# The last causal attention of a decoder on one core: two heads abreast with turned probabilities, or four abreast with keys-by-queries scores

## What was changed

The stage gets a class of its own, NarrowSelf. It takes four heads (a quad) at a time, one on each group of 32 rows, eight quads over both batches with no break between them. The scores are computed twice: queries by keys for VectorE to find the maxima, and, once the negated maxima are turned and added to the masked queries as a further row, keys by queries with the maximum already subtracted, so that the exponentials come out in the layout that weighs the values. Above the diagonal these are set to 0 by GpSimd, which multiplies the bits, taken as integers, by a 0/1 triangle. Columns of ones beside the values give the sums. The maxima, the turns of maxima and the ends of a batch share a ring of three banks. Moved too: the reciprocal and the curves of the next stage's taps are called earlier in the experts before, and the zeroing of the values goes from VectorE to GpSimd, inside the taps. The old class keeps only the wide case. Names shared by the two narrow classes change.

```diff
+class NarrowSelf:
+    SLOTS = (0, 2, 1, 3)
+    SPARE = (24, 24, 24, 0)
+    WINDOW = (48, 0, 64, 16)
+    QUADS, STEPS = 4 * B, 3
+    PARTS = {"a": (0, 1), "b": (2,), "c": (3,)}
+    KEYS = (((0, 0),), ((1, 0), (3, 384)), ((2, 0),))
...
+    def ring(self, key):
+        return self.c.bank[4 if key == ("end", B - 1) else self.places[key] % 3]
+    def probs(self, g):
+        return (self.c.probs if g % 2 == 0 else self.c.hidden)
+    def wait_free(self, pe, key):
+        k = self.places[key] - 3
+        if k >= 0:
+            if self.places.get(("end", 0)) == k:
+                pe.wait_ge(self.c.x_ready, 2 * self.index + 3)
+            else:
+                pe.wait_ge(*self.ring_taken.at(self.taken[k]))
...
+        def scores(n, part):
+            if n >= self.QUADS:
+                return
+            b = n // 4
+            if part == "a":
+                pe.wait_ge(*self.q_slots_ready.at(n + 1))
+                pe.wait_ge(*self.k_spare_ready.at(2 * b + self.version(n) + 1))
+            for i in range(4):
+                self.wait_free(pe, (part, n, i))
+                if n == 0 and part == "a" and i == 2:
+                    pe.wait_ge(*self.v_taken.at(2))
+                group = slice(32 * i, 32 * i + 32)
+                for qt in self.PARTS[part]:
+                    at = P if qt == 1 else 0
+                    last = c.mm(self.ring((part, n, i))[:, at:at + (qt + 1) * P],
+                                self.q_slots[group, n % 4, qt * P:(qt + 1) * P],
+                                self.k_spare[group, self.version(n), b * S:b * S + (qt + 1) * P])
+                last.then_inc(self.ring_filled.semaphore, 1)
+        def turn_peaks(n):
+            if n >= self.QUADS:
+                return
+            self.wait_free(pe, ("turn", n))
+            self.wait_taken(pe, ("c", n, 3))
+            for t in range(TT):
+                last = c.nc.tensor.transpose(self.ring(("turn", n))[:, t * P:(t + 1) * P],
+                                             self.peaks_of(n)[:, t * P:(t + 1) * P], c.const("ident"))
+            last.then_inc(self.ring_filled.semaphore, 1)
+        def shifted(n, step):
+            b, g = n // 4, self.STEPS * n + step
+            if step == 0:
+                self.wait_taken(pe, ("turn", n))
+            if g == 0:
+                pe.wait_ge(*self.v_taken.at(4))
+                pe.wait_ge(*self.q_taken.at(2))
+                pe.wait_ge(*self.k_spare_ready.at(4))
+            for i in range(4):
+                if g:
+                    pe.wait_ge(*self.probs_ready.at(4 * (g - 1) + i + 1))
+                group = slice(32 * i, 32 * i + 32)
+                for t, at in self.KEYS[step]:
+                    last = c.mm(c.bank[3 + i][:, at:at + S - t * P],
+                                self.k_spare[group, self.version(n), b * S + t * P:b * S + (t + 1) * P],
+                                self.q_slots[group, n % 4, t * P:S])
+                last.then_inc(self.shifted_ready.semaphore, 1)
+        def weigh(n, step):
+            b, g = n // 4, self.STEPS * n + step
+            pe.wait_ge(self.probs_cut, g + 1)
+            if step == 0 and n % 2 == 0:
+                pe.wait_ge(*self.out_taken.at(n // 2))
+            for t, at in self.KEYS[step]:
+                for i in range(4):
+                    window = 96 * i + self.WINDOW[self.slot(n)]
+                    last = c.mm(c.bank[7][32 * i:32 * i + 32, t * P:S], self.v[:, b * TT + t, window:window + 32],
+                                self.probs(g)[:, i, at:at + S - t * P], start=(step == 0 and n % 2 == 0), stop=False)
+            last.then_inc(self.weighted.semaphore, 1)
...
+        scores(0, "a")
+        scores(0, "b")
+        scores(0, "c")
+        scores(1, "a")
+        turn_peaks(0)
+        scores(1, "b")
+        for n in range(self.QUADS):
+            shifted(n, 0)
+            scores(n + 1, "c")
+            if n:
+                weigh(n - 1, 2)
+            turn_peaks(n + 1)
+            shifted(n, 1)
+            scores(n + 2, "a")
+            if n == 4:
+                turn_sums(0, 1)
+            if n == 5:
+                project(0)
+            weigh(n, 0)
+            scores(n + 2, "b")
+            if n == 2:
+                turn_sums(0, 0)
+            if n == 4:
+                spread(0)
+            if n == 6:
+                turn_sums(1, 0)
+            shifted(n, 2)
+            weigh(n, 1)
+        weigh(self.QUADS - 1, 2)
+        turn_sums(1, 1)
+        spread(1)
+        project(1)
+    def scalar(self, act):
...
+        def exps(n, step):
+            g = self.STEPS * n + step
+            width = sum(S - t * P for t, _ in self.KEYS[step])
+            for i in range(4):
+                act.wait_ge(*self.shifted_ready.at(4 * g + i + 1))
+                if i == 0 and g >= 2:
+                    act.wait_ge(*self.weighted.at(g - 1))
+                c.nc.scalar.activation(self.probs(g)[:, i, 0:width], c.bank[3 + i][:, 0:width],
+                                       ACT.Exp).then_inc(self.probs_ready.semaphore, 1)
...
+        for n in range(self.QUADS):
+            exps(n, 0)
+            if n and n % 2 == 0:
+                take_out(n - 1)
+            exps(n, 1)
+            if n + 3 < self.QUADS:
+                queries(n + 3)
+            exps(n, 2)
+        take_out(self.QUADS - 1)
+    def fill(self, pool):
+        v = self.c.nc.gpsimd
+        pool.wait_ge(self.c.x_ready, 2 * STAGES.index("l2f") + 2)
+        v.memset(self.v, 0.0).then_inc(self.filled.semaphore, 1)
+        for peaks in self.peaks:
...
+    def pool(self, pool):
+        c = self.c
+        for n in range(self.QUADS):
+            for step in range(self.STEPS):
+                g = self.STEPS * n + step
+                pool.wait_ge(*self.probs_ready.at(4 * g + 4))
+                for _, at in self.KEYS[step]:
+                    first = self.probs(g)[:, :, at:at + P].bitcast(U32)
+                    kept = c.const("kept_keys").bitcast(U32).unsqueeze(1).broadcast_to([P, 4, P])
+                    last = c.nc.gpsimd.tensor_tensor(first, first, kept, ALU.mult)
+                last.then_inc(self.probs_cut, 1)
...
+        def maxima(n, part):
+            if n >= self.QUADS:
+                return
+            for i in range(4):
+                key = (part, n, i)
+                self.wait_filled(dve, key)
+                for qt in self.PARTS[part]:
+                    at, width = P if qt == 1 else 0, (qt + 1) * P
+                    column = qt * P + 32 * i + self.SPARE[self.slot(n)]
+                    last = v.tensor_tensor_reduce(self.scratch[:, self.places[key] % 4, at:at + width], self.ring(key)[:, at:at + width],
+                                                  self.mask[:, S - width:S], -1.0, 3e38, ALU.add, ALU.min,
+                                                  self.peaks_of(n)[:, column:column + 1])
+                last.then_inc(self.ring_taken.semaphore, 1)
+        def shift_queries(n):
+            if n >= self.QUADS:
+                return
+            self.wait_filled(dve, ("turn", n))
+            queries = self.q_slots[:, n % 4, :]
+            v.tensor_tensor(queries, queries, self.ring(("turn", n))[:, :], ALU.add).then_inc(self.ring_taken.semaphore, 1)
...
+        take_queries(0)
+        take_values(0)
+        take_queries(1)
+        take_values(1)
+        maxima(0, "a")
+        maxima(0, "b")
+        maxima(0, "c")
+        maxima(1, "a")
+        shift_queries(0)
+        maxima(1, "b")
+        for n in range(self.QUADS):
+            maxima(n + 1, "c")
+            shift_queries(n + 1)
+            maxima(n + 2, "a")
...
+            maxima(n + 2, "b")
...
                                  c.bank[4 + k % 2][0:w, :]).then_inc(self.linear_taken, 1)
-            if beside and k == self.early + 2:
+            if beside and k == self.early - 2:
...
-            if beside and k == self.early + 10:
+            if beside and k == 6:
                 beside(dve)
...
+        beside(pool)
         pool.wait_ge(self.curves_ready, 3)
 
...
-        l3a = CausalAttention(c, ln, 9, "l3a", 8)
+        l3a = NarrowSelf(c, ln, 9, "l3a")
...
-            l3x.taps.pool(pool)
-            l3a.heads.pool(pool)
+            l3x.taps.pool(pool, l3a.fill)
+            l3a.pool(pool)
...
-            l3a.pad_values(dve)
...
+        "kept_rows": i[:, None] % 32 != np.array([24, 0]), "kept_keys": (i[:, None] <= i[None, :]).astype(np.uint32).view(np.float32),
```

More of the change, by code:

```diff
@@ L82, with __init__, at @@
 STAGES = list(PARAMS)
+class Since:
+    def __init__(self, semaphore, before):
+        self.semaphore, self.before = semaphore, before
+    def at(self, count):
+        return self.semaphore, self.before + count
 class Core:
@@ L165, in counted, with since @@
         return before
+    def since(self, name):
+        return Since(self.shared(name), self.used.get(name, 0))
     def const(self, name, rows=P):
@@ L502, in sum_column @@
```

(121 more changed lines are left out.)

203 lines of the change are left out of this document (187 added, 16 removed).

## The computation

```python
def _L3_attn_ref(query, key, value, in_proj_weight, out_proj_weight):
...
    projected = jnp.einsum('bte,fe->btf', query, in_proj_weight)
    packed = projected.reshape(B, T, 3, H, D).transpose(0, 3, 2, 1, 4)
    q, k, v = (packed[:, :, 0], packed[:, :, 1], packed[:, :, 2])
    q = q / jnp.sqrt(jnp.asarray(D, dtype=q.dtype))
    attention = jnp.einsum('bhtd,bhkd->bhtk', q, k)
...
    mask = jnp.where(qpos - kpos >= 0, 0.0, NEG_INF).astype(attention.dtype)
    attention = attention + mask[None, None]
    activation = jax.nn.softmax(attention, axis=-1)
    x = jnp.einsum('bhtk,bhkd->bhtd', activation, v)
    x = x.transpose(0, 2, 1, 3).reshape(B, T, E)
    out = jnp.einsum('bte,fe->btf', x, out_proj_weight)
    return out
...
    x = x + _L3_attn_ref(_layernorm(x, axis=-1), L3_attn_key, L3_attn_value, L3_attn_in_proj_weight, L3_attn_out_proj_weight)
```

## Where the time went without the edit

| what | us |
|---|---|
| time, median of 3 runs (lowest, highest) | 1552.75 (1552.28, 1559.77) |
| profiled execution, its own time | 1556.43 |
| its span in the profile | 1554.6 |
| TensorE busy in the span | 1418.6 (91%) |
| VectorE, ScalarE, GpSimd busy in the span | 809.2, 566.5, 245.7 |
| last causal attention, first projection (1077.79) to end of the last sum into x (1238.50) | 160.7 |
| TensorE busy in 1100 to 1160 and 1170 to 1230, of 60 each | 56.77, 59.46 |
| VectorE busy there | 36.44, 34.80 |
| ScalarE busy there | 39.37, 40.82 |

### Its profile

One profiled execution on the slowest core, in us unless ns is written; L12 is line 12 of the kernel. 1 busy time (PEld: TensorE's weight loads), 2 busy tenths in 40 slices (PEclk: granted clock), 3 DMA queues, 4 the chain that ended last, 5 costly groups with the idle time before them and its releaser, 6 DMA issues.

```text
span 1554.6 us, 19584 instructions
## 1 busy us (share of the span) xinstructions
PE 1418.6 (91%) x7060; PEld 808.3 (52%) x7060; DVE 809.2 (52%) x2145; ACT 566.5 (36%) x1433; POOL 245.7 (16%) x283
## 2 busy tenths in 40 slices
PE   7999999799978999999899789998989983789999
PEld 5754444488834444556365425444656662445443
DVE  4743333646544633567675536435655589533433
ACT  3453222134514422156164144333756522003333
POOL 0232000325400400000001001289500012000000
PEclk9999999899977999999999678999998976787999
DMA  6001100100000010100000000100200001000010
GB/s 248 1 1 41 41 21 1 43 1 1 1 1 1 15 43 15 41 1 2 0 2 1 0 1 1 41 27 1 109 1 1 1 2 48 0 0 1 27 41 14
DMA packets 8271, 32.63 MB, mean 21 GB/s; under 512 B 1296, under 2 KB 2416, under 8 KB 7536
## 3 DMA queue, kind: packets, MB, share of 16 engines
q1 hardware_dynamic: 8176, 31.38, 5.6%
HBM read 30.59 MB, written 0.52 MB: 20 GB/s over the span
## 4 chain that ended last, share of the span: by engine, by line
PE 84%; DVE 7%; issue 6%; ACT 2%; POOL 2%; DMA 0%; POOLq 0%; SPq 0%; DVEq 0%; ACTq 0%
PE bank L198 74%; PE bank L542 6%; DVE arena L1693 1%; PE bank L731 1%; PE bank L1547 1%; PE bank L570 1%; POOL arena L1102 1%; POOL arena L2478 1%; POOL probs L2482 0%; DVE arena L360 0%; ACT hidden L600 0%; PE bank L1584 0%; DVE probs L641 0%; DMA early_params<-in_params_l0a 0%; ACT hidden L1640 0%
## 5 line engine op out<-in xcount | busy, mean ns | idle before, releaser
L198 PE MATMUL bank<-arena 128*128 128x96 f32 (+16 forms) x1724 | 289.9, 409 | 70.4 <-DVE arena L1693 21.2
L2036 DVE TENSOR_TENSOR arena<-arena,bank 128x512 f32<-128x512 f32 (+1 forms) x240 | 160.5, 686 | 288.6 <-PE bank L198 171.1
L198 PE MATMUL bank<-h,expert_weights 128*128 128x512 f32 (+1 forms) x536 | 264.5, 598 | 0.0
L198 PEld LDWEIGHTS bank<-arena 128*128 128x128 f32 (+6 forms) x1724 | 158.4, 180 | 153.8 <-issue 51.6
L198 PE MATMUL bank<-arena,expert_weights 128*128 128x512 f32 (+1 forms) x480 | 237.7, 592 | 0.2 <-DVE arena L2036 0.2
L198 PEld LDWEIGHTS bank<-h,expert_weights 128*128 128x128 f32 (+1 forms) x536 | 101.0, 190 | 125.4 <-issue 122.3
L198 PEld LDWEIGHTS bank<-arena,expert_weights 128*128 128x128 f32 (+1 forms) x480 | 91.0, 190 | 109.5 <-issue 96.0
L1925 ACT ACTIVATE arena<-bank 128x512 f32<-128x512 f32 (+1 forms) x112 | 66.8, 596 | 198.1 <-PE bank L198 198.1
L600 ACT ACTIVATE probs<-probs,peaks 128x128 f32<-128x128 f32 (+3 forms) x128 | 70.5, 552 | 109.7 <-DVE peaks L641 109.2
L198 PE MATMUL bank<-turned_probs,arena 128*64 128x128 f32 (+3 forms) x1024 | 90.3, 282 | 0.6 <-DVE turned_probs L765 0.4
L198 PE MATMUL bank<-scaled_h,expert_weights 128*128 128x512 f32 x168 | 85.8, 592 | 0.0
(11 more groups left out here) (304 smaller groups left out, 2025.0 us busy)
## 6 DMA issues: line engine op xcount, KB each, us to landing
expert_weights<-in_l0f_experts SPq DMA_DIRECT2D x8, 768.0 KB, 4.3
expert_weights<-in_l1f_experts SPq DMA_DIRECT2D x8, 544.0 KB, 3.6
expert_weights<-in_l2f_experts SPq DMA_DIRECT2D x8, 512.0 KB, 3.5
early_params<-in_dft SPq DMA_DIRECT2D x2, 2048.0 KB, 10.3
expert_weights<-in_l3f_experts SPq DMA_DIRECT2D x8, 512.0 KB, 3.7
early_params<-in_params_l2a SPq DMA_DIRECT2D x1, 2061.5 KB, 11.0
params_l3x<-in_params_l3x SPq DMA_DIRECT2D x1, 1288.5 KB, 13.5
early_params<-in_params_l0x SPq DMA_DIRECT2D x1, 1024.5 KB, 7.3
```

What stands on the lines that cost most here:

```text
L198: return self.nc.tensor.matmul(out, lhsT, rhs, start=start, stop=stop, skip_group_check=True)
L2036: v.tensor_tensor(self.slot(k), self.slot(k), other, ALU.mult).then_inc(self.hidden_ready, 1)
```

## Measured

Change in run time: -1.6%.

The changed kernel takes 1526.26 us (median; lowest 1525.45) against 1552.51 us before: 26.3 us less, a ratio of 0.9844 with a 95% interval of 0.981 to 0.9878. Measured once more beside other kernels, it came to 0.983 (0.9799 to 0.9861).

What follows compares the result with a forecast made beforehand. VectorE was taken to replace TensorE as pace-setter, with holes making a quad 12.5 us. Eight quads (100 us), start (16) and tail (9) gave a stage of 125 instead of 161 us: kernel 1517 us, range 1500 to 1540.

Steps and rivals of the forecast that it cites:

- the turns of the probabilities: Changed stage, TensorE: transposes of probabilities removed, 1.35 us for eight and 20 per pair, about 3.2 of 8.2 us.
- the second pass of scores: Changed stage, TensorE: added scores, four heads abreast; three passes of 1280 columns a head, 3 x 2.65 = 8.0 us a quad.
- VectorE set the pace: Changed stage: VectorE takes over from TensorE, by width about 8 us a quad, plus 0.7 us for shifted queries.
- gave TensorE 8.7 too: Changed stage: TensorE needs 8.0 us a quad for three passes, plus 0.7 us of turned maxima.
- the quad with holes: Changed stage: ring of three banks and the wait for turned maxima leave holes; a quad put at 12.5 us.
- Eight quads at 12.5: Changed stage: all eight quads over both batches together take 100 us.
- A start of 16 us and a tail of 9: Ends of the changed stage: longer start, all maxima of the first quad, adds 16 us; the tail adds 9.
- without a restart: Between the two batches of the changed stage: the second batch no longer restarts; no separate size given.
- GpSimd's cut: Changed stage: GpSimd, 1.27 us a product of 512 elements and four a quad, fits underneath the other engines' work.
- The other side: Clock stays low, integer product costs twice the float: 18 us a quad, stage 174, kernel 1566; slower given 0.07.
- forecast to lose 36 us: Whole changed stage: 125 us instead of 161, 36 us less, giving a kernel of 1517 us.

## Afterwards

### Why the prediction was right, and where its sum was not

The forecast was 1517 us, within 1500 to 1540, faster; the time measured was 1526.3 us. The main cause of the gain is the one forecast: the turns of the probabilities, 20 for a pair of heads, are gone, and the second pass of scores that replaces them is cheap because four heads (a quad) run abreast. At full clock two pairs of heads took 16.4 us and the quad takes 13.53; the stage fell from 160.7 to 138.6 us. That abreast carries it was shown by taking all heads' scores from one group of 32 rows: 1743.5 us, slower than before the change. Half of its quad's 40.81 us came with the lower level of the clock (granted 0.50); scaled to full clock the quad would still take 20.4 us, an estimate, more than the two pairs before. What the turns alone were worth no run separates; by the row of the kernel before, 1.35 us for eight, 20 are 3.4 us a pair (the forecast said about 3.2). Abreast agrees with the Trainium skill, "TensorEngine Tiling (Array Packing)", section Theoretical Speedup, which gives up to four times for a dimension of at most 32; here the scores of four heads over 512 columns take 1.14 us together and those of one head alone 1.12.

- The forecast let VectorE set the pace with 8.7 us a quad, gave TensorE 8.7 too, and put the quad with holes at 12.5 us: this is the step that failed. VectorE's work was a little less (7.70 measured; the row it was taken from, 0.69 us for 512 columns, gives 7.6 unrounded). TensorE's was more: 11.18 us. The forecast counted the scores for the maxima as four abreast, like the other two passes. But they are written to a ring of three banks, so of every four heads the last waits for VectorE, and two times in three it then runs alone. With some 2.5 us more work, which is read from the rows and not from a run of its own, and 2.35 us of waits, a quad takes 13.53 us. With other work put in those waits, and nothing but TensorE's order changed, it took 12.00 us and the kernel 0.971 to 0.973 of the one before, instead of 0.984; that shows the waits as a cause. The 12.5 came nearer than its parts by luck: 3.8 us of holes on 8.7 us of work were forecast, and 2.35 on 11.18 measured.
- Eight quads at 12.5, 100 us: measured 115.6 (1093.76 to 1209.40). Seven took 14.2 on average: the lower level shows in the first two and the seventh (granted 0.50, 0.87 and 0.89), and one held the end of the first batch (15.1); the last took 16.4.
- A start of 16 us and a tail of 9: measured 17.3 (1076.48 to 1093.76) and 5.7. The second batch does run on without a restart.
- GpSimd's cut (the product that sets the triangle above the diagonal to 0) was forecast to fit underneath the rest: right for steady quads. It took 1.09 us for 512 elements, less than the 1.27 of a float product; doubling all cuts lengthened a steady quad by 0.52 us, and leaving them out did not shorten it (13.53 us). Only in the last quad do they show, 2.8 us.
- The other side, a clock that stays low and an integer product of twice the cost, 1566 us: it did not come; the stage's mean granted clock was 0.91. It was no idle fear: with the cuts doubled, two quads fell in part to the lower level (granted 0.59 and 0.82) and took 20.9 and 18.7 us.

The stage was forecast to lose 36 us and lost 22 to 24 (138.6 and, in a second profile, 137.0, against 160.7); that the kernel lost 26.3 is in part luck. Between the two profiled executions, 30.4 us apart, 22.1 lie in the stage and 6.4 in the last experts, which the change leaves alone and where the same work takes one of two times by the granted clock: 128.6 or 135.0 us in each of the traces compared.

### What to carry to other kernels

When a pass is widened to four abreast, count the banks it is written to: with a ring of three for four row groups the fourth waited here for the engine that drains, and then mostly ran alone. Issue work that needs no bank between the third and the fourth; here that alone was worth 1.5 us of a 13.5 us quad. And price a loop from rows at one level of the clock before reading totals: a doubled cost of 0.5 us a quad raised the stage by 18 us (156.5 against 138.6), most of it in stretches with a granted clock of 0.59 to 0.82.

### What was not expected of the hardware

- With all heads' scores taken from one group of 32 rows, TensorE was busy 40.81 of 40.81 us in a quad and the granted clock stayed at 0.50, quad after quad. The Trainium skill, "TensorE: Matmul & The Clock Gate", Part 1, says that the throttled state is the default and activity releases it; a TensorE that the records show as busy throughout was not released here.
- In the changed kernel's start the granted clock fell to 0.50 while TensorE was busy with the scores for the first maxima (10.00 of 10.00 us from 1090 to 1100). Sixteen extra full-height matmuls of 256 columns did not change that (0.50, busy 22.36 of 22.36 us). In the kernel that issues its scores in threes, whose start fell to 0.50 too, sixteen of 256 columns left it at 0.50 and sixteen of 512 columns kept it at 1.00 until they ended.
- GpSimd multiplied 512 32-bit integers a partition in 1.09 us, less than 512 floats (1.27); the second factor was a triangle of 128 columns read four times.
- The price of subtracting the row maximum: with that pass left out, a quad took 8.5 to 9.1 us instead of 13.5.
